# A transformer block on one core: TensorE's order of steps gets a preference for the tiling it is in, and projections, values and folded bias run as four column tiles

**Trace summary.** One profiled execution on the slowest core, in us unless ns is written; L12 is line 12 of the kernel. 1 busy time (PEld: TensorE's weight loads), 2 busy tenths in 40 slices (PEclk: granted clock), 3 DMA queues, 4 the chain that ended last, 5 costly groups with the idle time before them and its releaser, 6 DMA issues.

```text
span 1492.0 us, 25640 instructions
## 1 busy us (share of the span) xinstructions
PE 1372.3 (92%) x10276; PEld 657.1 (44%) x10276; DVE 1071.1 (72%) x1800; ACT 875.6 (59%) x1200; POOL 602.3 (40%) x521
## 2 busy tenths in 40 slices
PE   4679999999999899999998999999999899999994
PEld 2434434544454345444543454454444334644441
DVE  4765767786778577867786777776777774647767
ACT  3315756775567557755675667566675547655451
POOL 5556662326442563264426532643112212223234
PEclk9669999999999899999999999999999769999997
DMA  4481344353435344434354443444333700221112
GB/s 151 127 169 59 73 101 98 61 101 65 104 75 103 60 116 74 96 69 104 75 99 82 118 85 61 100 73 101 44 44 59 176 2 2 71 71 57 57 50 92
DMA packets 79788, 123.92 MB, mean 83 GB/s; under 512 B 14007, under 2 KB 49973, under 8 KB 79669
## 3 DMA queue, kind: packets, MB, share of 16 engines
q1 hardware_dynamic: 79668, 122.28, 38.2%
HBM read 70.85 MB, written 50.33 MB: 81 GB/s over the span
## 4 chain that ended last, share of the span: by engine, by line
PE 76%; ACT 7%; DVE 6%; POOL 4%; SPq 3%; DMA 3%; issue 2%; DVEq 0%; ACTq 0%; POOLq 0%
PE PV L981 18%; PE RING L967 12%; PE RING L941 11%; PE MI L909 7%; ACT PB L1321 5%; PE RING L1038 4%; PE MI L1004 4%; PE MI L918 3%; PE RING L1031 2%; PE RING L948 2%; PE MI L989 2%; PE RING L1032 2%; PE RING L1022 2%; DVE M L1114 2%; DMA split_parts<-EO 1%
## 5 line engine op out<-in xcount | busy, mean ns | idle before, releaser
L1321 ACT ACTIVATE PB<-RING 128x1024 f32<-128x1024 f32 (+2 forms) x640 | 580.1, 939 | 270.5 <-PE RING L967 266.7
L1114 DVE TENSOR_REDUCE M<-RING 128x2 f32<-128x1024 f32 (+3 forms) x448 | 501.2, 1145 | 171.6 <-PE RING L941 103.5
L981 PE MATMUL PV<-PB,V 128*17 128x512 f32 (+3 forms) x3072 | 338.1, 519 | 3.3 <-POOL PB L1390 2.8
L1390 POOL TENSOR_SCALAR_AFFINE_SELECT PB<-PB 128x512 f32<-128x512 f32 x256 | 163.1, 639 | 418.0 <-ACT PB L1321 417.9
L941 PE MATMUL RING<-QK 48*128 48x512 f32 (+3 forms) x1536 | 302.2, 416 | 27.9 <-ACT PB L1321 10.9
L967 PE MATMUL RING<-QK 50*128 50x512 f32 (+3 forms) x1536 | 293.7, 418 | 16.6 <-ACT PB L1321 8.5
L1114 DVE TENSOR_REDUCE MB<-RING 128x2 f32<-128x768 f32 (+2 forms) x192 | 198.0, 1044 | 74.8 <-PE RING L948 72.6
L941 PEld LDWEIGHTS RING<-QK 48*128 48x128 f32 x1536 | 151.0, 196 | 186.3 <-ACT PB L1321 73.5
L967 PEld LDWEIGHTS RING<-QK 50*128 50x128 f32 x1536 | 138.7, 192 | 183.3 <-issue 82.9
L948 PE MATMUL RING<-MASKK,MASKQ 64*128 64x64 bf16 x2048 | 123.5, 201 | 0.0
L909 PE MATMUL MI<-XT,WQ 128*128 128x512 f32 x224 | 119.0, 656 | 2.9 <-ACT EO L1294 1.6
(11 more groups left out here) (111 smaller groups left out, 1430.6 us busy)
## 6 DMA issues: line engine op xcount, KB each, us to landing
QK<-split_parts SPq DMA_DIRECT2D x372, 128.0 KB, 5.7
split_parts<-PARTS SPq DMA_DIRECT2D x64, 256.0 KB, 3.1
split_parts<-EO SPq DMA_DIRECT2D x64, 256.0 KB, 3.5
block_mid<-Y SPq DMA_DIRECT2D x16, 512.0 KB, 4.2
F_X<-block_mid SPq DMA_DIRECT2D x16, 512.0 KB, 5.6
X<-x SPq DMA_DIRECT2D x7, 1024.0 KB, 8.2
out<-F_Y SPq DMA_DIRECT2D x14, 512.0 KB, 3.0
QK<-NSROW SPq DMA_DIRECT2D x128, 8.0 KB, 1.9
```

What stands on the lines that cost most here:

```text
L981: ins = e.matmul(PV[32 * h:32 * h + 17, off:512], V[b % 2][:, j, 4 * (g % 4) + h, :], PB[(SLOTS * g + s) % 4][:, h, 0:n], start=(j == 0), ...
L1114: e.tensor_reduce(acc, ring(("max", g, s, u), pairs, n), AX.X, ALU.max).then_inc(v_max, 1)
L1321: e.activation(buf[:, :, pairs[0]:pairs[-1] + 1, :], ring(("score", g, s, u), pairs, n), ACT.Exp).then_inc(a_exp, 1)
L1390: e.affine_select(buf[:, :, 0:128], buf[:, :, 0:128], pattern=[[0, 4], [1, 128]], base=0, channel_multiplier=-1, compare_op=ALU.is_ge, fil ...
```

**Starting point.**

| what | value |
|---|---|
| median of three runs | 1501.37 us (1488.65 to 1508.28) |
| profiled execution, its own time | 1494.1 us |
| span of its profile | 1492.0 us |
| mean granted TensorE clock | 0.942 |
| busy: TensorE matmul, VectorE (DVE), ScalarE (ACT), GpSimd (POOL) | 1372.3, 1071.1, 875.6, 602.3 us |
| chain that ended last, share on TensorE | 76% |

**Computes.**

```python
def reference(x, qkv_w, qkv_b, proj_w, proj_b, U1, V1, b1, U2, V2, b2):
    x = x + _layernorm(attn(_layernorm(x)))     # x: (8, 1024, 256)
    x = x + _layernorm(ffn(_layernorm(x)))
    return x

def attn(x):
    qkv = x @ qkv_w.T + qkv_b                   # 768 columns: q, k, v
    q, k = rope(q), rope(k)                     # 16 heads of 16 features
    scores = einsum('bhid,bhjd->bhij', q, k) * 16 ** -0.5
    scores = where(causal, -inf, scores)        # above the diagonal
    out = einsum('bhij,bhjd->bhid', softmax(scores), v)
    return out @ proj_w.T + proj_b

def ffn(x):
    H = gelu(x @ U1 @ V1 + b1)                  # 256 -> 64 -> 1024
    return H @ U2 @ V2 + b2                     # 1024 -> 64 -> 256
```

**Change tried.** In the plan, a TensorE step in the tiling that the array has at the moment counts as due 1.5 slots earlier (`STAY`); `SLACK` is 0. The plan's cost of a tiling change goes from 100 to 200 ns, a start after standing still keeps 100 (`LOAD_ROWS`), and the cost of a masked maximum is raised by 85 ns. The projections of queries and keys, the values, the output projection and the folded bias are issued as four matmuls of 32 output columns of the array each, where one of 128 stood, and the plan counts them as "columns". The first sequence's gelu steps no longer wait for the last product, and later ones name that wait in the plan too.

```diff
     if what == "gelu":
-        return [("up", *at), ("down", at[0] - 2, 7)]
+        return [("up", *at), ("down", at[0] - 2, 7)] + ([("product", NG - 1, SLOTS - 1)] if at[0] else [])
...
-SWITCH = 100
+
+
+SWITCH, LOAD_ROWS, STAY, SLACK = 200, 100, 1.5, 0
...
         masked = what == "max" and open_end(*at[:2])
-        return pairs * (10 * n // 24 + 15 + 85 * masked)
+        return pairs * (10 * n // 24 + 15 + 170 * masked)
...
-    return {"score": "rows", "max": "rows", "product": "columns", "down": "columns"}.get(step[0], "whole")
+    return {"score": "rows", "max": "rows", "product": "columns", "down": "columns"}.get(
+        step[0], "columns" if step[0] in ("qk", "values", "fold", "proj") else "whole")
...
-                        found.append((max(t, there, free[engine]), due[q[0]], q, banks))
+                        t, press = max(t, there, free[engine]), due[q[0]]
+                        if engine == "PE" and tiling(q[0]) == mode:
+                            press -= STAY
+                        found.append((t, press, q, banks))
             if found:
                 start = min(f[0] for f in found)
-                pick = min((f for f in found if f[0] <= start), key=lambda f: (f[1], f[0]))
+                pick = min((f for f in found if f[0] <= start + (SLACK if engine == "PE" else 0)), key=lambda f: (f[1], f[0]))
...
-            if tiling(step) != mode or start > free["PE"]:
+            if tiling(step) != mode:
                 took += SWITCH
+            elif start > free["PE"]:
+                took += LOAD_ROWS
...
                     for k in range(2):
-                        ins = e.matmul(bank[:, :], WQ[:, k, 128 * m:128 * m + 128], XT[:, k, 512 * c:512 * c + 512],
-                                       start=(k == 0), stop=(k == 1))
+                        for r in range(0, 128, 32):
+                            ins = e.matmul(bank[r:r + 32, :], WQ[:, k, 128 * m + r:128 * m + r + 32],
+                                           XT[:, k, 512 * c:512 * c + 512], start=(k == 0), stop=(k == 1))
...
                     for j in (j0, j0 + 1):
                         for k in range(2):
-                            ins = e.matmul(m[:, 256 * (j - j0):256 * (j - j0) + 256], XT[:, k, 128 * j:128 * j + 128],
-                                           WQ[:, k, 512:768], start=(k == 0), stop=(k == 1))
+                            for r in range(0, 128, 32):
+                                ins = e.matmul(m[r:r + 32, 256 * (j - j0):256 * (j - j0) + 256],
+                                               XT[:, k, 128 * j + r:128 * j + r + 32], WQ[:, k, 512:768],
+                                               start=(k == 0), stop=(k == 1))
...
                 elif what == "gelu":
                     i, a, f = at
-
-                    w.wait_ge(p_pv, SLOTS * NG)
+                    if i:
+
+                        w.wait_ge(p_pv, SLOTS * NG)
```

More of the change, by code:

```diff
@@ L925, in tensor @@
                     for k in range(2):
-                        ins = e.matmul(m[:, 0:D], BVW[:, k, :], WP[:, k, :], start=(k == 0), stop=(k == 1))
+                        for r in range(0, 128, 32):
+                            ins = e.matmul(m[r:r + 32, 0:D], BVW[:, k, r:r + 32], WP[:, k, :], start=(k == 0), stop=(k == 1))
                     ins.then_inc(p_mi["fold"], 1)
@@ L1003, in tensor @@
                         for k in range(2):
-                            ins = e.matmul(m[:, 256 * (q - q0):256 * (q - q0) + 256], ATT[:, k, 128 * q:128 * q + 128],
-                                           WP[:, k, :], start=(k == 0), stop=(k == 1))
+                            for r in range(0, 128, 32):
+                                ins = e.matmul(m[r:r + 32, 256 * (q - q0):256 * (q - q0) + 256],
+                                               ATT[:, k, 128 * q + r:128 * q + r + 32], WP[:, k, :], start=(k == 0), stop=(k == 1))
                     ins.then_inc(p_mi["proj"], 1)
```

**Outcome.** The kernel now needs 3.2% less time.

The changed kernel takes 1448.07 us (median of four, 1444.75 to 1452.61), the kernel before 1504.63 us in the same session. The ratio is 0.968, 95% interval 0.963 to 0.973: 3.2% faster. The profiled executions differ by 49 us, 1492.0 against 1442.9 us of span.

A forecast was written before the change was run, and what follows sets the result against it. TensorE's busy time was taken to bound attention; 44 us of round trips, 6 of projections and 6 of feed-forward, less 20 of waits, made 36 us off 1501: forecast 1465 us, between 1425 and 1500.

The forecast's parts named there:

- saved round trips: Attention: 140 trips out of row tiling saved by paired products, 60 by projections beside them, 200 x 0.22 = 44 us.
- 6 us for projections: Projections: a step of 1.98 us may lose 0.05 us over some 130 steps, 6 us.
- 6 us for feed-forward: Feed-forward part: grouping the 64 down steps gives perhaps 5 us, the earlier gelu 1.
- 20 us for waits on score buffers: Attention: longer column visits run three score buffer sets dry, DVE and ACT stop, TensorE waits for banks; 20 us charged.
- The bound: Attention: TensorE sets the pace, busy 922.40 of 968.00 us; waits give back 45.6 us at most.
- The price: TensorE in attention: a round trip costs about 0.22 us, 0.14 for leaving the columns and 0.08 for entering them.
- the weight loads: Projections: a step may lose its share of slower weight loads, 0.05 us over some 130 steps, 6 us.
- the loosened wait of the first gelu steps: Feed-forward part: the earlier gelu gives perhaps 1 us.

The follow-up runs named there:

- run 27: No run's label but a count: the unchanged kernel before, executed 27 times with its clock listed, 1503.6 to 1506.9 us or 1482.2 to 1490.2 us.

**Why the time lay in the range and most of its reason did not.**

The forecast was 1465 us in 1425 to 1500, from 44 us for saved round trips between row and column tiling, 6 us for projections, 6 us for feed-forward, less 20 us for waits on score buffers. Measured: 1448.07 against 1504.63 us, 49 us between the profiled executions.

**The main cause** is a new order of attention's steps, in which the clock withholds less: 25.1 of the 49 us between the profiled executions (70.2 to 45.1 us). The cheaper work of TensorE makes up the rest: 11.1 us in the feed-forward, 10.7 us in the projections, 5.8 us in the other attention steps, less 3.8 us of more idle time. The projections' column form, together with the plan's notion that they are columns, is enough for the whole ratio: without the preference and with the plan's old costs, that kernel took 1452.97 us, ratio 0.969 (0.962 to 0.976); the whole change has 0.968 (0.963 to 0.973). It works in two ways. The form itself, in the old order, took 16 us off (ratio 0.987, 0.979 to 0.995), with 13.2 us less TensorE work at full clock. The order that the plan then makes took another 28 us off, with the same work (1293.5 and 1292.9 us) and the same idle time (114.2 and 112.9 us): what differs is the time withheld by the clock, 77.2 against 53.6 us. The columns are not the only way to such an order: the preference alone, with whole-array projections, had 48.7 us withheld and took 1472.76 us (ratio 0.986), and the changed kernel with its projections issued whole again, in the same order, lost only 4 us (1452.19 us, ratio 0.972).

**The bound was read rightly.** TensorE set the pace before and after, 92% busy in both, and the gain is 51.5 us of its busy time, while its idle time grew by 2 us.

**The step that failed is the saved round trips in attention, 200 of them for 44 us.** The preference was expected to pair products and put projections beside them. In the order of the changed kernel 26 of the column visits join products, against 21 before. Projections stood beside products in 46 visits already in the old order, and stand so in 54 now. Between the first score and the last product 1051 changes of tiling are left of 1132: about 40 round trips, not 200, and 46 of the 81 changes are saved by the column form in the old order already. The work of all attention steps but the projections fell from 854.0 to 848.2 us at full clock, 5.8 us. The code shows why the preference could do so little: it chooses only among steps that can start at the same earliest moment, and only up to 1.5 slots. Played through again, the plan of the changed kernel has a second product among the candidates behind 91 of the 384 products, and takes it 27 times; in the other 64 cases a score or maximum that was due more than 1.5 slots earlier went first. The price was about right: a 128-column product still held TensorE for 0.35 us in front of another tiling, 0.23 us in front of a projection in columns. The Trainium skill (TensorEngine Tiling (Array Packing), Key Properties) says that a change of tiling mode drains the engine; these two numbers agree.

**The projections were sized too small**, 6 us against 10.7 (246.6 to 235.9 us at full clock). Undoing the form in the new order added 12.8 us of that work, but only 4 us of time. That it comes from the weight loads, as the forecast had it, is not shown: with the form alone they were busy 611.2 us instead of 657.1, but they overlap the matmuls.

**The feed-forward was sized too small as well**, 6 us against 11.1 (206.1 to 195.0 us), of which 7.2 us show in the stage behind the last product (222.5 to 215.3 us). This is the one place where the preference is seen to save work: given to these steps alone, on top of the column form, it saved 58 changes of tiling in the plan and 9.8 us of TensorE work (205.8 to 196.0), 0.17 us for each change. All five kernels with the preference there needed 195.0 to 196.0 us, all five without it 205.8 to 206.3; the loosened wait of the first gelu steps, forecast at 1 us, shows no gain.

**The charge of 20 us for waits on banks did not fall due.** Idle time between steps went from 78.8 to 82.6 us, 3.8 us of the 20.

**What the sum had no term for is the granted clock.** Over the span it rose from 0.942 to 0.957; the time withheld from steps fell from 70.2 to 45.1 us, half of the 49. In the last six groups alone the clock went from 0.88 to 0.99 and the stage from 202.7 to 180.7 us. It goes with attention's order: three kernels with the order of before had 70.2, 77.2 and 79.3 us withheld, six with an order made anew 42.2 to 53.6. That is one profiled execution each, and the mean clock of one program varies (0.933 to 0.952 for the kernel before), but the medians over all executions part in the same way, 0.938 to 0.942 against 0.949 to 0.957. The last of the ten kernels, the whole change without the preference, had 81.2 us withheld and took 1499.88 us: there VectorE stood 29.0 us for loads of X, and TensorE ran at half clock behind each of the five longest stands, of 3.5 to 6.7 us. With VectorE's statistics on X ordered later it took 1457.56 us, ratio 0.977 (0.970 to 0.985), so 42 of the 52 us that it lacked to the whole change hung on these loads and the clock, not on the preference. What in an order keeps the clock stays open: the order of before lost 24 us of clock in its last six groups with just one wait over 1.5 us there. The Trainium skill (TensorE: Matmul & The Clock Gate, What's actually happening) says that the clock follows how busy the array has lately been; the stretches behind waits agree, but two kernels with equal idle time differed by 24 us in clock.

**The parts do not add up.** The preference alone gave 24 us, the form alone 16, the form with the preference in feed-forward 28 (ratio 0.983), and the whole change 3.2%; taken from the whole, the preference (with the wait for X mended), the new costs or the form cost 4 to 10 us each by the medians, 6 to 14 by the ratios. Any new order of attention that does not put VectorE behind a load seems to take most of the clock's 25 us once. That is read from the sums of the traces; no run held the clock fixed.

So the forecast came within 20 us of the time by luck: 38 us of round trips that were not saved were made up by 25 us of clock that the sum did not have, by 16 us of waits that did not come, and by 10 us of projections and feed-forward.

**What to carry to other kernels.**

Where one engine plays out a fixed order and is over 90% busy, compare two orders by three numbers: its work at full clock, its idle time and what the clock withheld; with the first two equal, the third alone was worth 23 us here. A tiling that matches the neighbour's can pay even where the whole array is used: here four column tiles of 32 took no longer than one matmul of 128 columns, and the products of the kernel needed 5.2 us less in all. Before a setting is credited or blamed for a new order, look whether the order has put an in-order engine behind a load that isn't there yet: that accident was worth 42 us, where the whole change was worth 57.

**What the runs showed of the hardware that was not expected.**

- Within one program the time follows the granted clock: the kernel before, run 27 times with its clock listed, took 1503.6 to 1506.9 us at 0.933 to 0.936 and 1482.2 to 1490.2 us at 0.950 to 0.952.
- A whole-array float32 projection of 512 columns split into four column tiles, 16 records instead of 4, holds TensorE 1.82 to 1.86 us instead of 1.91 to 1.92 (from one start to the next, at full clock).
- Waits of the same length left different stretches at half clock: behind waits of 1.9 to 2.7 us one order ran 89 us at half clock in groups 5 to 26 of attention, and a nearly equal order, with waits of the same lengths, 31 us in all. The second figure is from the fastest of four executions.
